# Audio tower on one core: x in rows of six tokens, attention weights issued by GpSimd, and the two halves of y summed by one VectorE instruction

## The chip, the cores and the metric

The kernel runs on one core of one Trainium2 chip. The time is the device time of one execution in microseconds. Three runs of the kernel before took 171.56, 172.51 and 172.75; their median is 172.51.

## What is computed

x is 8 sequences of 750 tokens of 64 numbers. Cut to what matters:

```
out = tanh(tanh(x @ W_in[0] + b) @ W_in[1] + b)          # token mixer, T
out = |core_diag| * out * out
out = tanh(tanh(out @ W_out[1] + b) @ W_out[0] + b)
h   = depthwise conv of out, 15 taps, stride 2           # 375 tokens
h   = h + attention(layernorm(h))    # causal relu attention, A: Wq, Wk, Wv, Wo
x2  = layernorm(h)
top 2 of 16 gates per token, softmax over the two        # gates
moe = sum_e gate_e * (relu(x2 @ w1[e] + b1[e]) @ w2[e] + b2[e])   # in, out
h   = h + layernorm(x2 + moe) * gamma + beta             # F
```

In attention the logits above the diagonal are set to 0, the rest passes a relu and is divided by the row number. All data is float32.

## The kernel before, in words

The eight sequences go in four pairs, g = 0 to 3, with the 64 features of the two sequences of a pair on the 128 partitions. Per pair there is a token mixer stage T, an attention and gating stage A, sixteen experts, and a final stage F. The experts run densely: each expert works on all 375 tokens of both sequences, scaled by the gate, so that a token that did not choose it adds nothing.

Every engine has its own written-out list of steps, the dictionary `plan` (L289 to L329), and walks through it in that order. Nothing is reordered at run time; a step waits on semaphores for its inputs, and everything behind it on the same engine waits with it. A name such as T2.3 is stage T, pair 2, step 3, and the engines that take part in a step have it each in their own list. The steps that matter here:

- S are set-up steps. S0.4 (VectorE, L673) waits for Wq, Wk and Wv and centres them; S0.1 turns Wo (TensorE L886, VectorE L671); S0.2 forms the products Wq Wk and Wv Wo (TensorE L893, L894) and copies them (VectorE L683). S0.5 (L688) takes the filter weights out of `band`, S0.8 (L662) scales a w_out matrix by the core diagonal, S0.10 to S0.13 (L705) subtract the last row of w1 and let SP copy w1 to the other half of the partitions.
- T0.0 is six transposes of x on TensorE (L919), and copies out of PSUM, by VectorE for pair 0 (L713) and by ScalarE for the others (L479). T0.1, T0.2 and T0.3 are products with a tanh on ScalarE after each, T0.2 also a squaring (VectorE L718 for pair 0, ScalarE L476 otherwise), T0.4 is the fourth product with a bias add by VectorE (L734, L727) and a tanh, T0.5 the convolution (L962), T0.6 transposes its result back (L970). T0.6 to T0.8 on VectorE and GpSimd are the statistics of the first layernorm.
- A0.1 is the product with Wq Wk (L980), A0.2 and A0.3 logits (L994), A0.4 the context (L1004), A0.5 the output product (L1010) and on VectorE the residual and the statistics (L768, L641), A0.7 the normalised tokens xa (L782), A0.8 their transposes, A0.9 to A0.11 the choice of the gates, A0.12 the gates to DRAM, from where SP loads them back, spread over partitions, in nine chunks per pair.
- E0.0 to E0.3 (L904) make the gated tokens of the first four experts of pair 0 without that detour. E0.0 on TensorE waits also for the residual `hres` of pair 3, since it uses the same banks.
- in0.0 is the first product of expert 0 of pair 0 (L1064), followed by a relu on ScalarE (L540); out0.0 is its second (L1078), which adds into two PSUM banks of y. gate0.0 is VectorE's product of tokens and gate (L861). b0.0 adds b2.
- F0.0 sums the two halves of y: ScalarE copies one bank to SBUF (L529), VectorE adds the other (L814). F0.1 turns and centres the sum (L1040) in bank z[0], F0.2 is cent_F (L818) and a square on ScalarE, F0.3 the variance and its root (GpSimd L592), F0.6 the output, F0.5 the stores. in1.2 waits for F0.2, out1.0 for F0.0, since they need those banks.
- W0.n is n matmuls of the identity by itself (L874), which keep TensorE's clock up while it waits. The list has 17 of them.

The DMAs of the set-up are issued by SP in the order of L396 to L418: x of pair 0, w_in, w_out, the last rows of w1, x of pair 1, Wq, Wk, Wv, Wo, x of pairs 2 and 3, and then w1 and w2. In `load_x` (L336) a partition holds six tokens of a sequence in a row for pair 0 (one run of 1,536 bytes), but three groups of two tokens for pairs 1 to 3 (runs of 512 bytes), so that a transpose of pairs 1 to 3 gives tokens in order without any stride. For pair 0 the copy at L713 puts them in order.

## Time and profile before

| | |
|---|---|
| median of three runs | 172.51 us |
| the profiled execution's own time | 172.21 us |
| its span, first to last instruction | 170.5 us |
| TensorE busy | 154.3 us (91%) |
| VectorE busy | 102.8 us (60%) |
| ScalarE busy | 90.6 us (53%) |
| GpSimd busy | 27.5 us (16%) |
| mean granted TensorE clock | 0.962 |

The profiled execution is 0.3 us below the median. Busy shares are averages over a start, in which much is waited for, a middle stage where T and A of all pairs run (about 20 to 49 us), and an expert stage to about 160 us. In the profile PE is TensorE's matmuls and PEld its weight loads, DVE is VectorE, ACT ScalarE, POOL GpSimd, SP the sync engine; a q behind a name is the engine's issuing of DMAs. A row of the table by stretch has, after the stretch, its length, the busy time and number of instructions of PE, PEld, DVE, ACT and POOL, then the granted clock, the share of the DMA engines and GB/s. A row of the timeline has start, length, engine, line, operation, output and input, and in brackets the idle time before it with what ended it. A row of the chain of waits has start, length and what the chain went through.

### The profile page before, as it was taken

How to read it: one execution, taken by the hardware profiler on the slowest of the kernel's cores; microseconds unless marked ns; L12 is line 12 of the kernel's file. 1: busy time of each engine (PE TensorE's matmuls, PEld its weight loads, DVE VectorE, ACT ScalarE, POOL GpSimd, SP SyncE). 2: the span in 40 equal slices, each digit the busy share in tenths (PEclk: the TensorE clock that was granted, in tenths of full speed). 3: DMA queues.
4: the chain of work that ended last, by engine and by line, in shares of the span. 5: the costliest groups of instructions: out<-in, count | busy, mean ns of one | idle time of the engine just before them, and what ended most of it. 6: DMA issues, size and time to landing. Idle time of an engine off the chain costs nothing.

```text
span 170.5 us, 4124 instructions
## 1 busy us (share of the span) xinstructions
PE 154.3 (91%) x1550; PEld 89.8 (53%) x1550; DVE 102.8 (60%) x418; ACT 90.6 (53%) x149; POOL 27.5 (16%) x45
## 2 busy tenths in 40 slices
PE   6996999999989999999979999999999999999600
PEld 5875974569935555435424535545544453566400
DVE  0424144689798787913688965789964277540151
ACT  2161259996567346555435564456666656566310
POOL 7950011030033330000033000030300003000030
PEclk9999569999999999999999999999999999999975
DMA  3253488510008940005894023779022699200002
GB/s 98 48 112 105 141 177 145 120 23 2 4 11 201 242 115 0 4 11 142 234 243 117 2 56 74 217 208 235 12 58 79 177 222 244 65 4 0 0 0 45
DMA packets 16792, 17.02 MB, mean 100 GB/s; under 512 B 8418, under 2 KB 12967, under 8 KB 16709
## 3 DMA queue, kind: packets, MB, share of 16 engines
q1 hardware_dynamic: 15609, 16.22, 38.5%
q10 hardware_dynamic: 844, 0.46, 0.9%
...
q14 instruction: 7, 0.06, 0.1%
...
## 4 chain that ended last, share of the span: by engine, by line
PE 64%; issue 16%; ACT 5%; SPq 4%; DMA 3%; DVE 3%; POOL 2%; POOLq 1%; DVEq 0%; ACTq 0%
PE z L1064 19%; PE y L1078 19%; PE a L994 4%; DMA w_in<-in_L_attn_Wv_dram 3%; PE a L1004 3%; PE a L980 2%; ACT buf_a L473 2%; PE z L962 2%; PE a L1025 2%; PE z L1040 2%; PE a L1010 1%; PE a L962 1%; PE z L919 1%; PE z L944 1%; SPq L408 1%
## 5 line engine op out<-in xcount | busy, mean ns | idle before, releaser
L540 ACT ACTIVATE hid<-z 128x750 f32<-128x750 f32 x64 | 50.2, 797 | 32.9 <-PE z L1064 20.5
L1064 PE MATMUL z<-xg,w_s 64*64 64x375 f32 x512 | 55.0, 482 | 1.8 <-issue 1.1
L1078 PE MATMUL y<-hid,w_s 64*64 64x375 f32 x512 | 53.3, 478 | 0.0
L861 DVE TENSOR_TENSOR xg<-xa_t,gate_all 128x375 f32<-128x375 f32 x60 | 31.6, 546 | 18.2 <-DMA gate_all<-gates_dram 10.5
L1078 PEld LDWEIGHTS y<-hid,w_s 64*64 64x64 f32 x512 | 22.0, 132 | 16.9 <-issue 11.7
L1064 PEld LDWEIGHTS z<-xg,w_s 64*64 64x64 f32 x512 | 19.2, 132 | 21.3 <-issue 14.4
L592 POOL TENSOR_TENSOR stat_A<-stat_A,minus_half 125x6 f32<-125x6 f32 x4 | 6.2, 1562 | 56.9 <-DVE stat_A L773 56.9
L592 POOL TENSOR_TENSOR stat_F<-stat_F,minus_half 125x6 f32<-125x6 f32 x4 | 5.8, 1440 | 51.1 <-DVE stat_F L651 51.1
L598 POOL TENSOR_TENSOR stat_t<-stat_t,minus_half 125x6 f32<-125x6 f32 x4 | 5.9, 1486 | 29.2 <-DVE stat_t L740 29.2
L762 DVE SCALAR_TENSOR_TENSOR attn<-a,causal_cap 125x125 f32<-125x125 f32 (+1 forms) x16 | 5.3, 350 | 8.8 <-PE a L994 8.3
L874 PE MATMUL a<-ident 128*128 128x128 f32 x44 | 8.3, 346 | 1.6 <-POOL ident L555 1.6
L874 PEld LDWEIGHTS a<-ident 128*128 128x128 f32 x44 | 7.2, 248 | 2.5 <-POOL ident L555 1.6
L994 PE MATMUL a<-q_t,ut 64*125 64x375 f32 (+2 forms) x48 | 7.2, 405 | 0.0
L814 DVE TENSOR_TENSOR y_t<-y,y_t 128x375 f32<-128x375 f32 x4 | 2.2, 548 | 8.3 <-ACT y_t L529 8.3
L509 ACT ACTIVATE attn<-a 125x250 f32<-125x250 f32 (+1 forms) x16 | 5.1, 328 | 3.0 <-PE a L994 1.9
L768 DVE SCALAR_TENSOR_TENSOR h<-a,stat_t,hres 125x64 f32<-125x64 f32 x24 | 5.0, 276 | 2.5 <-PE a L1010 2.5
L1004 PE MATMUL a<-attn,xv 125*64 125x375 f32 (+2 forms) x48 | 6.0, 382 | 0.0
L833 DVE SCALAR_TENSOR_TENSOR y_out<-scaled,stat_F,h 125x64 f32<-125x64 f32 x24 | 5.0, 279 | 1.4 <-POOL stat_F L592 1.4
L994 PEld LDWEIGHTS a<-q_t,ut 64*125 64x125 f32 x48 | 3.9, 182 | 3.6 <-ACT attn L509 1.8
L438 ACT ACTIVATE csq_F<-cent_F 125x384 f32<-125x384 f32 x4 | 2.1, 523 | 6.5 <-DVE cent_F L818 6.5
L1040 PE MATMUL z<-centring,y_t 128*125 128x128 f32 x24 | 3.6, 287 | 2.1 <-DVE y_t L814 1.3
L1004 PEld LDWEIGHTS a<-attn,xv 125*64 125x64 f32 x48 | 3.1, 136 | 4.3 <-issue 2.5
...
## 6 DMA issues: line engine op xcount, KB each, us to landing
gate_all<-gates_dram SPq DMA_DIRECT2D x54, 187.5 KB, 4.1
x_in<-in_x_dram SPq DMA_DIRECT2D x6, 187.5 KB
...
```

What stands on the lines that cost most here:

```text
L540: act.activation(hid[:, n % HID], z_pair[e % 2][:, :, 0:TO], ACT.Relu).then_inc(hid_ready.sem, 1)
L592: nc.gpsimd.tensor_tensor(stat[k][:, 2, :], stat[k][:, 1, :], minus_half[:], ALU.pow).then_inc(ln_rstd[k].sem, 1)
L598: nc.gpsimd.tensor_tensor(stat_t[g][:, 2, :], stat_t[g][:, 0, :], minus_half[:], ALU.pow).then_inc(ln_rstd["T"].sem, 1)
L762: nc.vector.scalar_tensor_tensor(out=dst, in0=src, scalar=0.0, in1=cap, op0=ALU.max, op1=ALU.min).then_inc(diag_ready.sem, 1)
L861: nc.vector.tensor_tensor(xg[:, n % XG], xa_t[g % 2][:], gate_all[:, e], ALU.mult).then_inc(xg_ready.sem, 1)
L874: mm(a0[:, 0:P], ident[:], ident[:], start=True, stop=True)
L962: ins = mm(conv_banks(g)[0][:, first[c]:stop[c]], by_tile(buf_b[g])[:, c, :], conv_w[:, c % 2, at:at + stop[c] - first[c]], start=c == 0, ...
L994: ins = mm((a0, a1)[b][0:TOK, at:at + (NR - m) * TOK], ut[g][f, m * TOK:(m + 1) * TOK], q_t[f, m * TOK:TO], start=True, stop=True)
L1004: ins = mm(a0[b * D:(b + 1) * D, m * TOK:TO], xv1[g][:, PAIR * m + b, :], attn[:, b, at[m]:at[m] + (NR - m) * TOK], start=m == 0, stop=m = ...
L1040: ins = mm(z[0][0][0:TOK, r * P:(r + 1) * P], y_t[:, 1, r * TOK:(r + 1) * TOK], centring[:], start=True, stop=True)
L1064: ins = mm(z[e % 2][b][q, 0:TO], w1_s[f, e, q], xg[f, n % XG], start=True, stop=True)
L1078: ins = mm(y[h][b * D:(b + 1) * D, 0:TO], w2_s[q, e, :], hid[q, (E * g + e) % HID, b], start=e == 0, stop=e == E - 1)
```

## The change

1. `load_x` loads all pairs as it did pair 0: six tokens in a row, one run of 1,536 bytes per partition. The transposes (L919) of all pairs now write every third column of the bank, so that the tokens stand in order there, and the copy at L713 is contiguous.
2. Wq, Wk, Wv and Wo are loaded from GpSimd's queue, behind its memset of w_tok. On SP's queue x of pair 1 comes ahead of w_out, x of pairs 2 and 3 behind w_out, and then last_row, b1, w1, w1_last, w2.
3. F0.0 is one VectorE reduction over both banks of y; ScalarE's copy and one hand-over go.
4. The lists of TensorE, ScalarE and VectorE are written anew; 7 warming matmuls are left of 17.

Of the lists only the lines that are spoken of are shown.

```diff
--- before.py
+++ after.py
@@ -156,7 +156,7 @@
         xe = [sb(f"xe{i}", [TOK, NJ, D]) for i in range(2)]
         hid = sb("hid", [F, HID, PAIR, TO])
 
-        y_t = sb("y_t", [P, 2, TO])
+        y_t = sb("y_t", [P, TO])
         scaled = sb("scaled", [TOK, NJ, D])
         y_out = sb("y_out", [TOK, NJ, D])
 
@@ -273,7 +273,7 @@
         xg_ready = signal("xg_ready", E)
         hid_ready = signal("hid_ready", E)
         y_added = signal("y_added", E)
-        yt_ready = signal("yt_ready", 2)
+        yt_ready = signal("yt_ready")
         y_turned = signal("y_turned")
         h2_beta_ready = signal("h2_beta_ready")
         y_out_ready = signal("y_out_ready", PAIR)
@@ -288,40 +288,39 @@
 
         plan = {
             "tensor": """
-                T0.0 W0.4 S0.8 T0.1 W0.2 T0.2 W0.5 T0.3 W0.4 T0.4 S0.1 W0.2 T0.5 S0.2 T1.0 T0.6 A0.1 T2.0 T3.0 A0.2
-                T1.1 T2.1 A0.3 T1.2 T3.1 A0.4 T2.2 T1.3 A0.5 T3.2 T2.3 T1.4 T3.3 T2.4 A0.8 T3.4 A0.9 T1.5 T2.5 T3.5
-                A1.1 T1.6 T2.6 T3.6 A0.12 E0.0 E0.1 A1.2 in0.0 E0.2 in0.1 E0.3 A1.3 in0.2 out0.0 out0.1 A1.4 out0.2
...
+                T0.0 S0.8 W0.3 T0.1 W0.3 T0.2 S0.1 T1.0 S0.2 T0.3 T1.1 W0.1 T0.4 T1.2 T0.5 T2.0 T3.0 T0.6 A0.1 T1.3
+                T2.1 A0.2 T1.4 A0.3 T2.2 T3.1 A0.4 T1.5 A0.5 T3.2 T1.6 T2.3 T3.3 T2.4 T3.4 A0.8 A0.9 A1.1 T2.5 T3.5
+                T2.6 T3.6 A0.12 E0.0 A1.2 in0.0 E0.1 A1.3 E0.2 in0.1 E0.3 A1.4 in0.2 out0.0 A1.5 in0.3 out0.1 in0.4
+                out0.2 in0.5 out0.3 b0.0 in0.6 out0.4 A1.8 in0.7 out0.5 A2.1 A1.9 in0.8 out0.6 in0.9 out0.7 in0.10
...
+                out1.9 in1.12 A3.3 out1.10 in1.13 A3.4 out1.11 out1.12 A3.5 in1.14 out1.13 in1.15 out1.14 in2.0
+                out1.15 in2.1 F1.1 A3.8 out2.0 out2.1 in2.2 in2.3 A3.9 in2.4 out2.2 in2.5 out2.3 in2.6 b2.0 out2.4
...
             "scalar": """
-                S0.0 S0.3 T0.1 T0.2 T0.3 T0.4 T0.5 T1.0 T0.6 A0.1 T2.0 T3.0 A0.2 T1.1 T2.1 A0.3 T1.2 T3.1 A0.4 T2.2
-                T1.3 T3.2 T2.3 T3.3 T1.4 A0.8 T2.4 T3.4 A0.10 T1.5 T2.5 T3.5 A1.1 T1.6 T2.6 T3.6 A0.12 E0.0 E0.1
...
+                S0.0 S0.3 T0.1 T0.2 T1.0 T0.3 T1.1 T0.4 T1.2 T0.5 T2.0 T3.0 T0.6 A0.1 T1.3 T2.1 A0.2 A0.3 T1.4 T2.2
+                A0.4 T3.1 T1.5 T3.2 T1.6 T2.3 T3.3 A0.8 T2.4 T3.4 A0.10 A1.1 T2.5 T3.5 T2.6 T3.6 A0.12 E0.0 A1.2
...
             "vector": """
-                T0.0 S0.6 S0.8 T0.2 S0.5 S0.4 T0.4 S0.1 S0.2 S0.14 T0.6 A0.2 T0.8 A0.3 S0.10 S0.11 S0.12 S0.13 A0.5
-                T1.4 A0.7 T2.4 H0.0 T3.4 A0.9 A0.10 A0.11 E0.0 E0.1 T1.6 E0.2 T1.8 E0.3 A1.2 T2.6 A1.3 T2.8 T3.6
-                gate0.4 T3.8 gate0.5 gate0.6 A1.5 gate0.7 gate0.8 A1.7 gate0.9 gate0.10 H1.0 gate0.11 gate0.12 A1.9
-                gate0.13 A1.10 gate0.14 A1.11 gate0.15 A2.2 A2.3 gate1.0 gate1.1 gate1.2 F0.0 A2.5 F0.2 gate1.3
-                A2.7 gate1.4 gate1.5 F0.3 gate1.6 F0.4 A2.9 gate1.7 A2.10 gate1.8 A2.11 gate1.9 F0.6 gate1.10 H2.0
...
+                T0.0 S0.6 S0.4 S0.1 S0.8 T0.2 S0.2 S0.5 T0.4 S0.14 T0.6 A0.2 T0.8 T1.4 A0.3 S0.10 S0.11 S0.12 S0.13
+                A0.5 T1.6 A0.7 T1.8 T2.4 H0.0 T3.4 A0.9 A0.10 A0.11 E0.0 T2.6 E0.1 A1.2 E0.2 T2.8 E0.3 A1.3 T3.6
+                gate0.4 T3.8 gate0.5 gate0.6 A1.5 gate0.7 gate0.8 A1.7 gate0.9 gate0.10 H1.0 gate0.11 A1.9 gate0.12
+                A1.10 gate0.13 A1.11 gate0.14 gate0.15 A2.2 gate1.0 A2.3 gate1.1 F0.0 gate1.2 gate1.3 gate1.4
+                gate1.5 F0.2 F0.4 A2.5 gate1.6 gate1.7 A2.7 gate1.8 gate1.9 F0.3 gate1.10 H2.0 A2.9 gate1.11 A2.10
...
             "gpsimd": """
                 T0.7 A0.6 T1.7 T2.7 T3.7 A1.6 A2.6 F0.3 A3.6 F1.3 F2.3 F3.3""",
             "sync": """
@@ -335,12 +334,6 @@
 
         def load_x(eng, g, b, cuts=(0, TOK)):
             src = x[PAIR * g + b].rearrange("(p c) d -> p c d", c=NT)
-            if g:
-                src = x[PAIR * g + b].rearrange("(c p s) d -> p c s d", c=NR, s=2)
-                for p0, p1 in zip(cuts, cuts[1:]):
-                    dst = x_in[g][p0:p1, b].rearrange("p (c s) d -> p c s d", s=2)
-                    eng.dma_start(dst, src[p0:p1]).then_inc(x_in_ready[g], 32 // (len(cuts) - 1))
-                return
             for p0, p1 in zip(cuts, cuts[1:]):
                 eng.dma_start(x_in[g][p0:p1, b], src[p0:p1]).then_inc(x_in_ready[g], 32 // (len(cuts) - 1))
 
@@ -399,22 +392,19 @@
                 sp.dma_start(w_tok[b * D:(b + 1) * D, 0:2, b * D:(b + 1) * D],
                              w_in.rearrange("n d m -> d n m")).then_inc(ld_in, 16)
             for b in range(PAIR):
+                load_x(sp, 1, b)
+            for b in range(PAIR):
                 sp.dma_start(w_tok[b * D:(b + 1) * D, 2:4, b * D:(b + 1) * D],
                              w_out.rearrange("n d m -> d n m")).then_inc(ld_out, 16)
-            sp.dma_start(last_row[:], w1[:, DX, :]).then_inc(ld_row, 16)
-            for b in range(PAIR):
-                load_x(sp, 1, b)
-            for i, w in enumerate((wq, wk, wv)):
-                sp.dma_start(w_in3[:, i, :], w).then_inc(ld_attn, 16)
-            sp.dma_start(wo_s[:], wo).then_inc(ld_turn, 16)
             for g in (2, 3):
                 for b in range(PAIR):
                     load_x(sp, g, b)
+            sp.dma_start(last_row[:], w1[:, DX, :]).then_inc(ld_row, 16)
+            sp.dma_start(w1_s[DX:D].rearrange("h e f -> h (e f)"), b1.rearrange("e f -> (e f)").unsqueeze(0)).then_inc(ld_b1, 16)
+            sp.dma_start(w1_s[0:DX], w1[:, 0:DX, :].rearrange("e h f -> h e f")).then_inc(ld_w1, 16)
             sp.wait_ge(ld_row, 16)
             sp.dma_start(w1_last[:].rearrange("h e f -> h (e f)"),
                          last_row[:].rearrange("e f -> (e f)").partition_broadcast(DX)).then_inc(ld_w1, 16)
-            sp.dma_start(w1_s[DX:D].rearrange("h e f -> h (e f)"), b1.rearrange("e f -> (e f)").unsqueeze(0)).then_inc(ld_b1, 16)
-            sp.dma_start(w1_s[0:DX], w1[:, 0:DX, :].rearrange("e h f -> h e f")).then_inc(ld_w1, 16)
             sp.dma_start(w2_s[:], w2.rearrange("e f h -> f e h")).then_inc(ld_w2, 16)
             walk("sync", {"S": setup, "A": stage_a, "F": stage_f})
             sp.wait_ge(stored.sem, stored.after(NG - 1, PAIR))
@@ -524,10 +514,7 @@
                     act.copy(gates_t[:], a1[0:NJ * E, 0:TOK]).then_inc(gates_t_ready.sem, 1)
 
             def stage_f(g, s):
-                if s == 0:
-                    act.wait_ge(y_added.sem, y_added.after(g, E))
-                    act.copy(y_t[:, 0], y[0][:, 0:TO]).then_inc(yt_ready.sem, 1)
-                elif s == 2:
+                if s == 2:
                     square("F", g)
                 elif s == 5:
                     store(act, g, 1)
@@ -555,6 +542,9 @@
             nc.gpsimd.affine_select(out=ident[:], in_=ident[:], compare_op=ALU.not_equal, fill=1.0, base=0,
                                     pattern=[[-1, P]], channel_multiplier=1).then_inc(const_pool, 1)
             nc.gpsimd.memset(w_tok[:], 0.0).then_inc(zeroed, 1)
+            for i, w in enumerate((wq, wk, wv)):
+                pool.dma_start(w_in3[:, i, :], w).then_inc(ld_attn, 16)
+            pool.dma_start(wo_s[:], wo).then_inc(ld_turn, 16)
             nc.gpsimd.memset(w_qk[:], 0.0).then_inc(zeroed, 1)
             nc.gpsimd.memset(w_vo[:], 0.0).then_inc(zeroed, 1)
             chain(nc.gpsimd.memset(causal_cap[:], BIG))
@@ -708,9 +698,7 @@
                 if s == 0:
                     for h in range(2):
                         dve.wait_ge(x_turned.sem, x_turned.after(g, h + 1))
-                        dst = buf_a[g][:, halves[h]].rearrange("q (p c) -> q c p", c=NR)
-                        src = banks_of(g)[h][:, 0:HT].rearrange("q (c p) -> q c p", p=TOK)
-                        nc.vector.tensor_copy(dst, src).then_inc(xt_ready.sem, 1)
+                        nc.vector.tensor_copy(buf_a[g][:, halves[h]], banks_of(g)[h][:, 0:HT]).then_inc(xt_ready.sem, 1)
                 elif s == 2:
                     for h in range(2):
                         dve.wait_ge(tanh2.sem, tanh2.after(g, h + 1))
@@ -810,8 +798,7 @@
                 link = chains["F"].at(g)
                 if s == 0:
                     dve.wait_ge(y_added.sem, y_added.after(g, E))
-                    dve.wait_ge(yt_ready.sem, yt_ready.after(g, 1))
-                    nc.vector.tensor_tensor(y_t[:, 1], y[1][:, 0:TO], y_t[:, 0], ALU.add).then_inc(yt_ready.sem, 1)
+                    nc.vector.tensor_reduce(y_t[:], y_pair[:, :, 0:TO].rearrange("p h t -> p t h"), AX.X, ALU.add).then_inc(yt_ready.sem, 1)
                 elif s == 2:
                     dve.wait_ge(y_turned.sem, y_turned.after(g, 1))
 
@@ -916,7 +903,7 @@
                     pe.wait_ge(x_in_ready[g], 32 * PAIR)
                     for b in range(PAIR):
                         for c in range(NR):
-                            ins = nc.tensor.transpose(banks[b][:, c * TOK:(c + 1) * TOK],
+                            ins = nc.tensor.transpose(banks[b][:, c:HT:NR],
                                                       x_in[g][:, b, 2 * c:2 * c + 2, :].rearrange("p s d -> p (s d)"),
                                                       ident[0:TOK, 0:TOK])
                         ins.then_inc(x_turned.sem, 1)
@@ -1035,9 +1022,9 @@
                     if g == 0:
                         pe.wait_ge(centring_ready, 1)
                     pe.wait_ge(hid_ready.sem, min(E * (g + 1) + 1, NG * E))
-                    pe.wait_ge(yt_ready.sem, yt_ready.after(g, 2))
+                    pe.wait_ge(yt_ready.sem, yt_ready.after(g, 1))
                     for r in range(NR):
-                        ins = mm(z[0][0][0:TOK, r * P:(r + 1) * P], y_t[:, 1, r * TOK:(r + 1) * TOK], centring[:],
+                        ins = mm(z[0][0][0:TOK, r * P:(r + 1) * P], y_t[:, r * TOK:(r + 1) * TOK], centring[:],
                                  start=True, stop=True)
                     ins.then_inc(y_turned.sem, 1)
 
@@ -1071,7 +1058,7 @@
                     pe.wait_ge(xe_ready, XE)
                     pe.wait_ge(ld_b2, 16 * PAIR)
                 if g and e == 0:
-                    pe.wait_ge(yt_ready.sem, yt_ready.after(g - 1, 2))
+                    pe.wait_ge(yt_ready.sem, yt_ready.after(g - 1, 1))
                 for h in range(2):
                     q = slice(h * D, (h + 1) * D)
                     for b in range(PAIR):
```

## Rows read from the trace of the kernel before

**Rows 1.** The page, second part: granted clock in 40 slices of 4.26 us.

```profile
PEclk9999569999999999999999999999999999999975
```

**Rows 2.** Table by stretch, two microseconds of the start.

```profile
15.00:16.00 1.00, 0.15 (x1) 0.11 (x1) 0.73 (x3) 0.00 (x0) 0.00 (x0) 1.00 0.36 106
...
18.00:19.00 1.00, 1.00 (x7) 1.00 (x6) 0.00 (x0) 0.00 (x0) 0.00 (x0) 0.50 0.36 109
```

**Rows 3.** Chain of waits, 9 to 46 us.

```profile
9.30 5.91 DMA w_in<-in_L_attn_Wv_dram
...
17.13 2.54 PE a L962 x12
...
20.30 1.44 PE z L919 x6
...
22.39 1.25 PE a L980 x2
23.64 1.00 PE z L919 x6
24.63 0.64 PE y L919 x6
...
43.93 1.34 PE y L962 x12
45.27 0.70 PE a L980 x2
```

**Rows 4.** Timeline, the start.

```profile
1.48 0.53 POOL L557 MEMSET w_tok<- 128x512 f32 x1
...
5.12 1.29 DVE L713 COPY buf_a<-y 128x375 f32<-128x375 f32 x2 [3.93 <-PE y L919]
...
10.32 1.01 DVE L718 TENSOR_TENSOR buf_b<-buf_a 128x376 f32<-128x376 f32 x2 [2.02 <-ACT buf_a L466]
...
10.57 6.48 SPq L342 DMA_DIRECT2D x_in<-in_x_dram  x4
...
13.14 1.53 PE L951 MATMUL y<-w_tok,buf_c 128*125 128x128 f32 x12
...
14.61 0.36 DVE L688 COPY conv_w<-band 125x128 f32<-125x128 f32 x2 [3.27 <-DMA band<-filt_pad]
```

**Rows 5.** Timeline, 25 to 50 us.

```profile
25.20 0.90 PE L994 MATMUL a<-q_t,ut 64*125 64x375 f32 x4
...
29.72 2.49 DVE L705 TENSOR_TENSOR w_s<-w_s,w_last 63x512 f32<-63x512 f32 x4 [0.40 <-DMA w_s<-in_L_ffn_w_dram]
...
33.52 1.24 DVE L768 SCALAR_TENSOR_TENSOR h<-a,stat_t,hres 125x64 f32<-125x64 f32 x6 [1.31 <-PE a L1010]
...
45.20 1.03 DVE L849 TENSOR_TENSOR xe<-xa,gates 125x384 f32<-125x384 f32 x2
...
47.76 0.83 PE L904 MATMUL y<-ident,xe 125*128 125x125 f32 x6 [0.71 <-ACT hres L494]
...
49.34 0.86 PE L1064 MATMUL z<-xg,w_s 64*64 64x375 f32 x8
```

**Rows 6.** DMA issues: KB each, median us from issue to landing.

```profile
x_in<-in_x_dram SPq DMA_DIRECT2D x6, 187.5 KB
...
beta_b<-in_L_ffn_beta_dram POOLq DMA_DIRECT2D x1, 31.2 KB, 5.5
```

**Rows 7.** Table by stretch, and chain of waits, expert stage.

```profile
84.00:110.00 26.00, 24.29 (x248) 12.00 (x252) 20.17 (x86) 13.40 (x24) 3.12 (x2) 1.00 0.49 124
...
86.58 1.06 issue
```

**Rows 8.** Timeline of the last y sum; and line L727.

```profile
160.18 0.47 ACT L529 COPY y_t<-y 128x375 f32<-128x375 f32 x1 [1.09 <-PE y L1078]
...
160.75 0.55 DVE L814 TENSOR_TENSOR y_t<-y,y_t 128x375 f32<-128x375 f32 x1 [7.59 <-ACT y_t L529]
...
L727 DVE TENSOR_TENSOR buf_b<-z,bias_last x2: 951/951/951, 36.8 to 39.1; 125x768 f32<-125x768 f32 x2
```

More of the change, by code:

```diff
@@ L296, in audio_tower @@
-                in0.14 in0.15 A2.4 out0.14 out0.15 A2.5 in1.0 in1.1 F0.1 out1.0 out1.1 in1.2 in1.3 A2.8 in1.4
-                out1.2 A2.9 A3.1 in1.5 in1.6 out1.3 b1.0 in1.7 out1.4 in1.8 out1.5 out1.6 A2.12 in1.9 A3.2 in1.10
-                out1.7 A3.3 in1.11 in1.12 out1.8 A3.4 in1.13 out1.9 A3.5 out1.10 in1.14 out1.11 in1.15 out1.12
-                out1.13 out1.14 out1.15 in2.0 A3.8 in2.1 F1.1 A3.9 out2.0 in2.2 in2.3 out2.1 in2.4 out2.2 in2.5
-                out2.3 b2.0 in2.6 out2.4 A3.12 in2.7 out2.5 in2.8 out2.6 in2.9 out2.7 in2.10 out2.8 in2.11 out2.9
@@ new lines, in audio_tower @@
+                T2.1 A0.2 T1.4 A0.3 T2.2 T3.1 A0.4 T1.5 A0.5 T3.2 T1.6 T2.3 T3.3 T2.4 T3.4 A0.8 A0.9 A1.1 T2.5 T3.5
+                T2.6 T3.6 A0.12 E0.0 A1.2 in0.0 E0.1 A1.3 E0.2 in0.1 E0.3 A1.4 in0.2 out0.0 A1.5 in0.3 out0.1 in0.4
+                out0.2 in0.5 out0.3 b0.0 in0.6 out0.4 A1.8 in0.7 out0.5 A2.1 A1.9 in0.8 out0.6 in0.9 out0.7 in0.10
+                out0.8 in0.11 out0.9 in0.12 A1.12 out0.10 in0.13 A2.2 out0.11 out0.12 in0.14 out0.13 in0.15 out0.14
+                A2.3 out0.15 in1.0 A2.4 in1.1 F0.1 A2.5 out1.0 in1.2 in1.3 out1.1 in1.4 out1.2 in1.5 out1.3 b1.0
@@ new lines, in audio_tower @@
+                in1.6 A2.8 out1.4 in1.7 A2.9 A3.1 out1.5 in1.8 out1.6 in1.9 out1.7 in1.10 out1.8 A2.12 in1.11 A3.2
+                out1.9 in1.12 A3.3 out1.10 in1.13 A3.4 out1.11 out1.12 A3.5 in1.14 out1.13 in1.15 out1.14 in2.0
+                out1.15 in2.1 F1.1 A3.8 out2.0 out2.1 in2.2 in2.3 A3.9 in2.4 out2.2 in2.5 out2.3 in2.6 b2.0 out2.4
+                in2.7 out2.5 in2.8 A3.12 out2.6 in2.9 out2.7 in2.10 out2.8 in2.11 out2.9 in2.12 out2.10 in2.13
+                out2.11 in2.14 out2.12 in2.15 out2.13 out2.14 out2.15 in3.0 in3.1 F2.1 out3.0 out3.1 in3.2 in3.3
```

30 lines of the change are left out of this document (13 added, 17 removed).

## The prediction

> **What bounds the kernel now.** I read the page first: TensorE is busy 91% of the span, VectorE and ScalarE under 61%, and the chain of waits that ended last is mostly TensorE. So a microsecond is worth something only if TensorE does useful work in it that it now does later. The granted clock [rows 1] comes next, because a busy TensorE at half speed looks like a bound TensorE: there is one dip, in slices 5 and 6, about 17 to 25 us. The table by microsecond [rows 2] shows what stands ahead of it: TensorE is busy 0.15 us of the one from 15 to 16, and at 18 it runs at 0.50, the lower level of 1.2 GHz. The start of the chain [rows 3] gives the cause. The last attention weight, Wv, is issued at 9.30 and lands 5.91 later, at 15.2; VectorE stands at step S0.4 for it, the bias add T0.4 waits behind, and the convolution of pair 0 (T0.5, L962) starts only at 17.13. All that follows runs at half speed: that convolution takes 2.54 us for 12 matmuls, against 1.34 for 12 of pair 3 at full clock, and the same product A0.1 (L980) takes 1.25 against 0.70. At 24.6 the clock is back: six transposes take 0.64 where six took 1.00 a microsecond before.
>
> From there to the first expert step in0.0 at 49.34 [rows 5] TensorE has little idle time, and from in0.0 to the end it has some: of the 26 us from 84 to 110 it is busy 24.29, and the chain names 1.06 us of bare waiting at 86.58 [rows 7].
>
> **Part 1: loads.** SP now issues the loads of pair 1 right after w_in, not behind w_out and last_row, and the loads of pairs 2 and 3 before all of w1. Wq, Wk, Wv and Wo leave SP for POOL, behind the memset of w_tok, which starts at 1.48 and takes 0.53 [rows 4], so they are issued between about 2.0 and 4.3, at some 0.55 an issue. The nearest price is POOL's own slowest load in the trace, beta with 5.5 us to landing [rows 6]: Wv issued at 3.5 to 3.8 is then there by 9.3, the others by 9.8. Bounds: as fast as 3 us (6.8), or still as late as now (15.2, rival D). POOL's memsets, gate loads and their landings shift by about 2.3 us; nobody needs them before S0.14 and H0.0, so I take 0, with 0.3 if S0.14 is late. w_out, now queued behind pair 1, is needed for S0.8 at about 10.4.
>
> A row of six tokens has the same bytes. The x loads of pairs 1 to 3 (six of 187.5 KB, 1.15 MB) run at 109 GB/s [rows 2, 6]; at that rate they take 10.6 us. Starting 2 us after their issue at 3.4 they end at 16, where they now end near 19; pair 1 is in by 9. If the three times longer runs move faster, the more so; I take no gain from them. SP, which stood 6.48 us issuing the last four [rows 4], comes to w1 earlier.
>
> **Part 2: order at the start.** Now by the new list. T0.0: the two VectorE copies turn contiguous on both sides. They take 1.29 together where the two squarings of the same width without stride take 1.01 [rows 4], so −0.2. TensorE loses ten of 17 warming matmuls, which covered waits and cost nothing. VectorE does S0.4 (0.7) and S0.1 (0.2) ahead of S0.8 and of the squaring T0.2, so that squaring starts at about 10.8 instead of 10.32, and T0.3, 0.4 later. In between TensorE does S0.1, T1.0 and S0.2. T1.1 stands ahead of T0.4, which starts at about 13.5 instead of 13.14 and ends at 15.0; T1.2 fills the next 0.8. The filter band still lands at 14.6 (L688) and no longer has S0.4 between it and T0.4. So T0.5 starts at about 16.1, not 17.13: 1.0 earlier. TensorE's only gap is then some 0.3 us, where 2.4 held 0.9 of work, so I let the clock stay at 1.0.
>
> The sum up to the end of T3.0, 25.27 in the trace [rows 3]: T0.5 earlier 1.0; T0.5 at full clock 2.54 − 1.34 = 1.2; S0.2 (0.63, from 19.67 to 20.30) and T1.0 (1.44) already done, 2.07; A0.1 1.25 − 0.70 = 0.55; T2.0 1.00 − 0.64 = 0.36; T0.6 (21.75 to 22.39) some 0.2. That is 5.4: TensorE stands at 19.9 where it stood at 25.3, and has T1.1 and T1.2 behind it too, 0.8 each as in0.0 of the same shape [rows 5]. If TensorE alone set the pace, in0.0 would come 5.4 + 1.6 = 7.0 earlier. But the attention chain of pair 0 is a pace of its own. A0.2 now starts at 25.20; in the new order T1.3 and T2.1 stand before it, so it starts at about 19.9 + 1.7 = 21.6, 3.6 earlier. From A0.2 to the gated tokens of E0 (45.20) are 20.0 us, then E0.0 waits until 47.76 for the residual of pair 3 [rows 5]. That last wait shrinks as TensorE has less left, by at most 2.5. The chain thus gives 3.6 to 6.1, TensorE 7.0. I take **5.3** for in0.0.
>
> On this chain sits w1: VectorE's first subtraction of S0.10 starts at 29.72, just after its load, and four of them precede h2 (A0.5) at 33.52 [rows 5]. With x out of the way about 3 us earlier I put w1's landing at 24 to 27; VectorE gets to it near 25. I cost it at nothing, and its cover is thin (rival B).
>
> **Part 3: transposes with stride.** For pairs 0 to 3 a transpose now writes every third column of a bank: 24 instructions. No row of before shows a strided PSUM write. Below: 0 (the engine streams as many columns). Above: three times the 0.64 of six [rows 3], +1.3 a pair, 5.1 in all. The nearest row is VectorE's strided write, 1.29 against 1.01, a quarter more: 0.16 a pair, **+0.5** in all. The Trainium skill (SBUF — State Buffer, Door 1: The DMA port swizzle) says that PSUM has 8-byte lines and that any non-contiguous access to it "significantly slows down matmuls". That speaks against this change; it gives no figure, and no row here shows it. By that rule the sum would be rival C's.
>
> **Part 4: the y sum.** Per pair one ScalarE copy (0.47), a hand-over of 0.10 and a VectorE add (0.55), 1.12 us in a row [rows 8], become one reduction over 750 elements. The nearest row is VectorE's add over 768 elements in two banks, 0.95, so 0.93; from below 0.8, and twice that, 1.9, if hopping between banks costs double. It is on the path at the end: **−0.2**, with +0.8 as the upper bound. In the middle the copy leaves ScalarE, 1.9 us in all, off the path; VectorE gains 1.5 of work, with room (60% busy). One new risk: F1.1 now comes after in2.1 alone (0.63) behind out1.15, less than the reduction, so TensorE may stand 0.4 there.
>
> **Part 5: order in the expert phase.** Of the 1.7 us that TensorE loses between 84 and 110, 1.06 are F0: cent_F (F0.2) stands on VectorE behind the whole of A2.5, and in1.2 waits for it. The new list puts four gates, F0.2 and F0.4 ahead of A2.5. I take −1.7 for the stretch, +0.4 for F1.1: **−1.3**. Below: −2.2; above: 0.
>
> **The sum.** −5.3 + 0.5 − 0.2 − 1.3, and −0.2 for the copies of T0.0, which is eaten by the squaring's delay: −6.3. The profiled execution took 172.21, 0.3 below the median of three, 172.51. 172.2 − 6.3 = 165.9; carried to the median, **166.2**; I say 166.0.
>
> **Rivals.**
> A, the clock falls anyway (13%). The x transposes of T1.0 replace warming matmuls. Then T0.5, T0.6, A0.1 and T2.0 keep their slow durations (1.2 + 0.2 + 0.55 + 0.36) and the steps behind add about 0.7: 3.0 later, 169.0. For it: ten matmuls of warming go. Against: the recovery at 24 falls among transposes [rows 3]. The skill (TensorE: Matmul & The Clock Gate, Part 4: PE-mode transpose) says that transposes in that mode do not count as busy for the clock; in this trace the clock came back while T1.0, T0.6, A0.1 and T2.0 ran, of which only A0.1 is no transpose, so I weigh it low.
> B, w1 is late (10%). If it lands at 29.7 as now, A0.5 comes at 32.4 against 33.5 and the lead is 1.1 to 3, not 5.3: 168.5 to 170.4, say 169.5. Against: 3 us of queue are freed.
> C, strided writes at three times the cost (10%): +4.6 beyond my 0.5, of which T0.0's and T1.0's lie partly in waits, 3.5: 169.5.
> D, slower (5%): the weights are no earlier. S0.4 now stands ahead of the squaring T0.2 in VectorE's order, so from a landing at about 10 every microsecond later delays everything. At 15.2 the squaring starts at 16.1 and not at 10.8, 5.3 later, TensorE idles there and the clock falls (3.0): 166.0 + 8.3 = 174.3. It outweighs the gain from a landing near 14. For it: POOL's loads share engines with x. Against: its slowest load takes 5.5.
> E, the lead is spent later (4%): in0.0 is earlier, but the gate chunks come no faster and the new expert order loses its 1.3: within 1%, 171.5.
>
> My own forecast holds 58%. **Range:** 163.8 (chain at 6.1, TensorE's stalls at −2.2) to 170.6, which takes in A, B and C. About 1% is what a measurement here can tell from no change: faster by more 0.88, the same 0.06 (E and the edge of B), slower 0.06 (D and what I do not foresee).
>
> **What would show it.** Right: no dip of the clock after 14 us; T0.5 at 16.1; A0.2 near 21.6; in0.0 near 44; y sum near 0.93; less than 0.7 idle on TensorE around F0. Wrong: S0.4 waiting past 10 for its load (D); VectorE standing at S0.10 (B); six transposes over 1 us at full clock (C); a clock at 0.5 after 16 (A); F0 or F1 with a stall of over 1 us.

## The result, and the profile after

The changed kernel is slower. Its median is 175.07 us (10 runs, 172.71 to 176.01), that of the kernel before, run beside it, 171.40 (10 runs): a ratio of 1.015, with a 95% interval of 1.009 to 1.022. The ratios leave out executions over 1.5% above the fastest of their kernel, so they are not the quotients of the medians. The prediction said 166.0 us, with a range of 163.8 to 170.6. The profiled execution took 174.51 us, its span is 172.5. Below, "lead" is how early in0.0, the first expert product, starts, and "stage" is the time from there to the end of the span.

The page of the changed kernel: engines, and granted clock in 40 slices.

```profile
PE 151.4 (88%) x1530; PEld 86.2 (50%) x1530; DVE 104.1 (60%) x418; ACT 89.0 (52%) x145; POOL 29.7 (17%) x49
...
PEclk9999879999999999999999999999999999999985
```

TensorE's share fell from 91% to 88%, and the dip of the clock is still there, in the same two slices but shallower: 8 and 7 where [rows 1] has 5 and 6. The chain of waits shows what ends last at the start (start, duration, what):

```profile
4.78 4.14 DMA filt_pad<-filt_row
...
8.94 8.83 DMA band<-filt_pad
...
19.45 1.99 PE a L949 x12
```

The chain no longer goes through Wv [rows 3]. It goes through the filter: the write of `filt_pad` takes 4.14 us to land, then `band` 8.83, and T0.5 (now L949) starts at 19.45 where it started at 17.13. The timeline of the same stretch (start, duration, engine, line; in brackets the idle time before and what ended it):

```profile
3.44 1.11 SPq L338 DMA_DIRECT2D x_in<-in_x_dram  x2
...
7.02 0.34 DVE L664 TENSOR_REDUCE w_sum<-w_in 64x3 f32<-64x192 f32 x1
...
8.94 0.26 ACTq L439 DMA_DIRECT2D band<-filt_pad  x1
9.24 0.58 ACT L456 ACTIVATE buf_b<-y,vec_cols 128x376 f32<-128x376 f32 x1 [3.16 <-PE z L922]
...
11.27 0.86 PE L906 MATMUL z<-ident,x_in 125*128 125x125 f32 x6
...
17.80 0.36 DVE L678 COPY conv_w<-band 125x128 f32<-125x128 f32 x2 [4.24 <-DMA band<-filt_pad]
18.19 1.02 DVE L722 TENSOR_TENSOR buf_b<-y,bias_last 125x384 f32<-125x384 f32 x2
```

The attention weights are no longer an issue: VectorE starts S0.4 at 7.02. Pair 1 is in by 11.27, where T1.0 runs. But x of pair 1 is issued at 3.44, ahead of the last `filt_pad` write at 4.78. ScalarE waits for that write in S0.3 and holds up the tanh of T0.1 with it, until 9.24 (the product that this tanh reads, y, was done about a microsecond earlier; the label in the bracket names z, the other half). The band then lands at 17.8, and VectorE stands 4.24 us for it with the bias adds of T0.4 (L722) behind. Two lines of the table by microsecond (busy time of PE, PEld, DVE, ACT, POOL; then clock, DMA share, GB/s) show the cost:

```profile
17.00:18.00 1.00, 0.00 (x0) 0.00 (x0) 0.20 (x2) 0.00 (x0) 0.00 (x0) 1.00 0.33 125
...
21.00:22.00 1.00, 1.00 (x7) 1.00 (x7) 0.00 (x0) 0.94 (x2) 0.00 (x0) 0.50 0.76 176
```

TensorE is idle for 2.77 us before T0.5, and from 20.3 the clock is at 0.50, the level of 1.2 GHz, for 3.4 us (6.8 before). The work that was moved ahead (T1.0, S0.2, T1.1, T1.2, all done by 16.7) just pays for the late T0.5. The lead is gone: in0.0 starts at 49.60, against 49.34 [rows 5].

The stage then takes 122.9 us instead of 121.1. TensorE's idle time from in0.0 up to the last y sum adds up to 4.7 us, against 2.5 before. Four places hold 4.4 of it, here from the timeline and the waits:

```profile
64.52 0.54 PE L1003 MATMUL a<-ident,xa 125*128 125x125 f32 x3 [1.49 <-DVE xa L770]
...
87.54 1.49 PE L1051 MATMUL z<-xg,w_s 64*64 64x375 f32 x16 [0.58 <-issue]
...
116.06 0.89 PE L1027 MATMUL z<-centring,y_t 128*125 128x128 f32 x6 [0.86 <-DVE y_t L801]
...
141.05 0.89 PE L1027 MATMUL z<-centring,y_t 128*125 128x128 f32 x6 [1.47 <-DVE y_t L801]
```

```profile
DVE xg L848 <- DMA gate_all<-gates_dram: 17.2, 10, 3.9
```

The stall at F0 fell from 1.7 (TensorE's idle time between 84 and 92 us before) to 0.58. In its place TensorE waits 1.49 at A1.8, 0.86 at F1.1 and 1.47 at F2.1. VectorE waits 17.2 us in all for the gate chunks that come through device memory, against 10.5 before. The chain of waits at F2 says how that reaches TensorE:

```profile
135.35 3.67 DMA gate_all<-gates_dram
...
139.51 0.54 DVE xg L848
140.06 0.86 DVE y_t L801
140.91 0.14 issue
141.05 0.91 PE z L1027 x6
```

The chunk holds the gates of experts 2 and 3 of pair 3. VectorE stands at gate3.2 for it, and F2.0, the y sum, comes behind gate3.2 and gate3.3 in VectorE's list:

```profile
139.05 1.01 DVE L848 TENSOR_TENSOR xg<-xa_t,gate_all 128x375 f32<-128x375 f32 x2 [2.02 <-DMA gate_all<-gates_dram]
139.97 0.93 DVE L801 TENSOR_REDUCE y_t<-y 128x375 f32<-128x750 f32 x1
```

At A1.8 it is the same pattern, one step longer: the gates were written at 49.2 with 3.45 us to landing, the chunk landed at 58.8, and the layernorm A1.5 stands behind gate0.6.

Both orders, gate3.2 and gate3.3 ahead of F2.0 and gate0.6 ahead of A1.5, stand in VectorE's list of before as well. What the new lists changed is the timing around them. TensorE comes to A1.8 right behind out0.4, where it did out0.5, out0.6, in0.7 and in0.8 first. And the gates of pair 3 are made later. The copy out of PSUM that comes just before their write to device memory, in the kernel before and in the changed one:

```profile
124.57 0.26 ACT L524 COPY gates_t<-a 96x125 f32<-96x125 f32 x1
...
128.01 0.25 ACT L514 COPY gates_t<-a 96x125 f32<-96x125 f32 x1
```

That is 75.2 us behind in0.0 before and 78.4 after.

### The profile page after: what moved, and what is told of

It reads as the page before. It is cut to its first block, busy times and chain, and to the rows that moved or that the text cites. A ratio compares the mean times of both kernels' runs of the same rounds, so it can differ in the third digit from the quotient of the medians.

```text
span 172.5 us, 4076 instructions
## 1 busy us (share of the span) xinstructions
PE 151.4 (88%) x1530; PEld 86.2 (50%) x1530; DVE 104.1 (60%) x418; ACT 89.0 (52%) x145; POOL 29.7 (17%) x49
## 4 chain that ended last, share of the span: by engine, by line
PE 26%; DMA 23%; issue 17%; DVE 16%; SPq 7%; ACT 4%; POOL 3%; ACTq 2%; POOLq 1%; DVEq 0%
DMA gate_all<-gates_dram 10%; DMA gates_dram<-gates_t 5%; DMA band<-filt_pad 5%; PE z L1051 5%; SPq L374 4%; PE y L1065 4%; DVE xg L848 3%; DMA filt_pad<-filt_row 2%; SPq L358 2%; DVE h L756 2%; POOL stat_A L582 2%; PE z L938 2%; PE z L949 2%; DVE halves_A L631 2%; DVE y_out L820 1%
## 5 line engine op out<-in xcount | busy, mean ns | idle before, releaser
L1051 PE MATMUL z<-xg,w_s 64*64 64x375 f32 x512 | 58.8, 480 | 0.9 <-issue 0.6
L1065 PE MATMUL y<-hid,w_s 64*64 64x375 f32 x512 | 57.4, 480 | 0.0
L848 DVE TENSOR_TENSOR xg<-xa_t,gate_all 128x375 f32<-128x375 f32 x60 | 32.0, 547 | 25.5 <-DMA gate_all<-gates_dram 17.2
L1051 PEld LDWEIGHTS z<-xg,w_s 64*64 64x64 f32 x512 | 21.5, 132 | 19.8 <-issue 15.1
L1065 PEld LDWEIGHTS y<-hid,w_s 64*64 64x64 f32 x512 | 21.2, 132 | 18.9 <-issue 13.1
L801 DVE TENSOR_REDUCE y_t<-y 128x375 f32<-128x750 f32 x4 | 3.7, 932 | 6.4 <-PE y L1065 6.4
L861 PE MATMUL a<-ident 128*128 128x128 f32 x24 | 6.2, 426 | 1.6 <-POOL ident L542 1.6
L631 DVE BATCH_NORM_STATS2 halves_T<-hres 125x6 f32<-125x64 f32 x24 | 3.4, 212 | 6.0 <-ACT hres L484 5.9
L861 PEld LDWEIGHTS a<-ident 128*128 128x128 f32 x24 | 5.2, 315 | 2.7 <-POOL ident L542 1.6
L1027 PEld LDWEIGHTS z<-centring,y_t 128*125 128x125 f32 x24 | 2.9, 187 | 5.9 <-issue 3.8
```

What stands on the lines that cost most here:

```text
L631: ins = nc.vector.bn_stats(out=halves_of[k][:, j, :], in_=src[:, j, :])
L848: nc.vector.tensor_tensor(xg[:, n % XG], xa_t[g % 2][:], gate_all[:, e], ALU.mult).then_inc(xg_ready.sem, 1)
L861: mm(a0[:, 0:P], ident[:], ident[:], start=True, stop=True)
L1027: ins = mm(z[0][0][0:TOK, r * P:(r + 1) * P], y_t[:, r * TOK:(r + 1) * TOK], centring[:], start=True, stop=True)
L1051: ins = mm(z[e % 2][b][q, 0:TO], w1_s[f, e, q], xg[f, n % XG], start=True, stop=True)
L1065: ins = mm(y[h][b * D:(b + 1) * D, 0:TO], w2_s[q, e, :], hid[q, (E * g + e) % HID, b], start=e == 0, stop=e == E - 1)
```

## Experiments

Each ratio is against the kernel before, with its 95% interval. Each edit says whether it starts from the changed kernel or from the one before.

**Is the band the late load?** The changed kernel, with the band's load in two DMAs:

```diff
-act.dma_start(band[:, 0:BANDW], shifts).then_inc(ld_band, 16)
+act.dma_start(band[0:112, 0:BANDW], bass.AP(filt_pad, 0, [[1, 112], [1, BANDW]])).then_inc(ld_band, 16)
+act.dma_start(band[112:125, 0:BANDW], bass.AP(filt_pad, 112, [[1, 13], [1, BANDW]])).then_inc(ld_band, 16)
```

> The changed kernel, but the filter band is loaded as 112 and 13 partitions instead of 125 at once, so that it is spread over more DMA engines; nothing else. Theory 'start': the band lands at 14.5 or before instead of 17.8, T0.5 starts near 16, in0.0 comes 3 to 5 us earlier than 49.6, and the time falls by as much: ratio to before 0.985 to 0.995. Theory 'lists': in0.0 comes earlier, but most of it is kept from the end only if the gates come as much earlier; the expert stage still takes 2 us more than before: ratio 0.99 to 1.00. If the lead at in0.0 is there and the ratio stays above 1.005, something in the expert stage takes it back.

Measured: 0.996 (0.991 to 0.9999). Timeline:

```profile
16.06 0.36 DVE L678 COPY conv_w<-band 125x128 f32<-125x128 f32 x2 [1.78 <-DMA band<-filt_pad]
...
17.71 1.52 PE L949 MATMUL a<-conv_w,buf_b 125*128 125x122 f32 x12 [0.30 <-ACT buf_b L477]
...
19.07 0.81 PE L906 MATMUL z<-ident,x_in 125*128 125x125 f32 x6
```

The band is used 1.7 us earlier, TensorE waits 0.30 instead of 2.77, the clock does not fall before the end of the span, and in0.0 comes at 46.2, 3.4 earlier. Band and T0.5 (17.71) are still later than the 14.5 and 16 expected. The same computation thus goes from 1.5% slower to level with the kernel before or barely faster: the late band is the cause of most of the lost lead, shown by taking part of its lateness away. Two limits: the profiled execution, 169.36 us, is the shortest of twelve, and four of the twelve, from 172.45 to 177.22, had a mean granted clock of 0.958 to 0.973, like the changed kernel's own; none of these four was profiled. The stage in this profile is 121.1, as short as before, with the new lists.

**Is it x in front of it?** The changed kernel, with the x loads of pairs 1 to 3 in 112 and 13 partitions instead, the band in one piece:

```diff
-load_x(sp, 1, b)
+load_x(sp, 1, b, (0, 112, TOK))
...
-load_x(sp, g, b)
+load_x(sp, g, b, (0, 112, TOK))
```

> The changed kernel, but x of pairs 1 to 3 is loaded as 112 and 13 partitions, as x of pair 0 is already. Theory 'start' (x of 125 partitions keeps few DMA engines busy for 10 us, and the band shares them): x is in by about 10 us instead of 16, the band lands before 13, w1 comes earlier, T0.5 at 16; ratio to before 0.98 to 0.99. If the band is late for another reason (its source in DRAM is written late), it stays after 14 and the ratio above 0.995.

Measured: 0.988 (0.980 to 0.996). Table by microsecond, and timeline:

```profile
9.00:10.00 1.00, 1.00 (x11) 0.73 (x7) 0.22 (x1) 0.94 (x2) 1.00 (x3) 1.00 0.92 269
...
11.22 0.16 DVE L654 SCALAR_TENSOR_TENSOR core_abs<-vec_cols 128x1 f32<-128x1 f32 x1 [1.64 <-DMA w_tok<-in_L_tok_W_out_dram]
```

The DMA share is 0.92 at 269 GB/s, where x in one piece stays near 0.36 and 109 GB/s [rows 2]. The band, itself unchanged, is no longer waited for: it is issued at 6.8 instead of 8.9, and VectorE copies it without a wait at 13.3, so that it took at most 6.5 us instead of 8.8. So x in one piece held back both the issue and the transfer of the band. The next load in line is now late: w_out, queued behind pair 1, holds VectorE for 1.64, TensorE is idle from 10.5 to 12.3 and the clock falls there, before T0.5, for 3.4 us. T0.5 starts at 17.8 and not at 16, in0.0 is at 46.4, the stage 121.9.

w_out ahead of pair 1, on top of that:

```diff
-for b in range(PAIR): load_x(sp, 1, b, (0, 112, TOK))
 for b in range(PAIR): sp.dma_start(w_tok[...], w_out...)
+for b in range(PAIR): load_x(sp, 1, b, (0, 112, TOK))
```

> The changed kernel with x of pairs 1 to 3 loaded as 112 and 13 partitions, and w_out ahead of x of pair 1 on SP. In the run with the split alone VectorE stood 1.6 us at the core scaling for w_out (landed 11.2) and the clock fell from 12.3 to 15.7. If that wait cost it the start: w_out lands by 8.5, no clock at 0.5 before the end, T0.5 at 15.5 to 16, in0.0 at 44 to 45 instead of 46.4, ratio 0.975 to 0.985. If not, in0.0 stays above 46 and the ratio at 0.988.

Measured: 0.983 (0.976 to 0.990), in0.0 at 46.4 again, the stage 121.8. The interval overlaps that of the run before it. The clock stays up and the ratio is in the range expected, but in0.0 is not at 44 to 45: T1.0 now waits 1.1 us for x, and T0.4, behind it, is no earlier.

**Is SP's new order to blame?** The changed kernel, with SP's order of before (the order of the loads, shortened):

```diff
-x(pair 1), w_out, x(pairs 2, 3), last_row, b1, w1, w1_last
+w_out, last_row, x(pair 1), x(pairs 2, 3), w1_last, b1, w1
```

> The changed kernel with SP's loads in the order of before (w_out, last_row, x of pair 1, x of pairs 2 and 3, then w1); the attention weights stay on GpSimd's queue. Theory 'SP order' (x issued 2.5 us earlier on SP lies in the way of ScalarE's writes of filt_pad and of the band behind them): ScalarE's wait for filt_pad ends near 8.1 again, T0.1 starts its tanh before 8.6, the band lands at 14.6 to 15.7, T0.5 starts 2 us earlier than 19.4, ratio 0.99 to 1.00. Rival 'long runs' (the 1,536-byte runs themselves take the engines from the band): the band still lands after 17, ratio above 1.01.

Measured: 1.014 (1.009 to 1.019), in0.0 at 49.5, the stage 123.1. Timeline:

```profile
14.40 1.19 PE L906 MATMUL z<-ident,x_in 125*128 125x125 f32 x6 [4.05 <-DMA x_in<-in_x_dram]
```

The band is issued at 6.4 instead of 8.9, so that part of the reading holds; when it lands can't be read here, since VectorE comes to it only at 17.1, without a wait. But the new list has T1.0 ahead of T0.3 on TensorE, and with x late it waits 4.05 us there. Lists and load order must go together: here x is late for a list that expects it early, in the changed kernel the band.

**Are the lists to blame?** The changed kernel, with the instruction lists of before (SP's order stays new; the start of TensorE's list):

```diff
-T0.0 S0.8 W0.3 T0.1 W0.3 T0.2 S0.1 T1.0 S0.2 T0.3 T1.1 W0.1 T0.4 T1.2 T0.5 ...
+T0.0 W0.4 S0.8 T0.1 W0.2 T0.2 W0.5 T0.3 W0.4 T0.4 S0.1 W0.2 T0.5 S0.2 T1.0 ...
```

> The changed kernel with the three step lists of the kernel before (without the four F0 steps of ScalarE). Theory 'lists' (the new lists put the gates of pairs 1 to 3 later and lose some 2.5 us in the expert stage): the loss goes away, ratio to before 0.985 to 1.00, and the gates of pair 3 (copy of gates_t) stand near 124.5 again, not at 128. Theory 'start' (the filter band comes 3.2 us later because of the loads, and that is the whole loss): ratio 1.01 to 1.02, T0.5 at 19 or later, everything after it shifted by the same amount.

Measured: 1.026 (1.020 to 1.032), above the ranges of both theories. The new loads with the old lists are worse still: the band is used at 18.9, S0.4 is behind it in VectorE's old list and starts at 19.1, in0.0 is at 51.6. The stage takes 121.5, against 122.9 with the new lists, and the gates of pair 3 are copied 75.7 us behind in0.0 instead of 78.4.

**The weights on GpSimd alone**, in the kernel before:

```diff
-sp.dma_start(w_in3[:, i, :], w); sp.dma_start(wo_s[:], wo)
+pool.dma_start(w_in3[:, i, :], w); pool.dma_start(wo_s[:], wo)
```

> The kernel before with one part of the change: Wq, Wk, Wv and Wo loaded from GpSimd's queue behind its memset of w_tok. All else, the lists too, as before. If the wait for Wv held T0.4 back at 15.2, T0.5 now starts when the band is there (14.6), near 16.2 instead of 17.1, and the clock may or may not fall; ratio 0.985 to 0.995. If the band takes over as the late one (lands after 15), T0.5 does not move and the ratio is 1.00.

Measured: 1.006 (1.001 to 1.010). Timeline:

```profile
15.72 0.36 DVE L688 COPY conv_w<-band 125x128 f32<-125x128 f32 x2 [4.24 <-DMA band<-filt_pad]
16.00 0.34 DVE L674 TENSOR_REDUCE w_sum<-w_in 64x3 f32<-64x192 f32 x1
```

The band, 14.61 in [rows 4], is used at 15.72; x of pairs 2 and 3 now follows pair 1 without the weights between, and runs beside it. S0.4 stands behind the band, and T0.5 starts at 17.89: early weights alone buy nothing.

**The rows of six tokens alone**, with the strided transposes, in the kernel before:

```diff
-src = x[...].rearrange("(c p s) d -> p c s d", c=NR, s=2)
+src = x[...].rearrange("(p c) d -> p c d", c=NT)
...
-nc.tensor.transpose(banks[b][:, c * TOK:(c + 1) * TOK], ...)
+nc.tensor.transpose(banks[b][:, c:HT:NR], ...)
```

> The kernel before with one part of the change: x of all pairs in rows of six tokens, transposes of every third column, contiguous copies for pair 0. Orders, lists and queues as before. Rival 'long runs': the band lands at 16 to 18 instead of 14.6 and the ratio is 1.01 to 1.02. Theory 'SP order': the band lands at 14.6 to 15.2, ratio 0.998 to 1.005. Either way: six transposes at full clock take 0.8 us as before if strided PSUM writes are free, over 1.2 if not.

Measured: 0.988 (0.984 to 0.993). Timeline:

```profile
9.85 3.05 SPq L339 DMA_DIRECT2D x_in<-in_x_dram  x4
...
14.77 0.36 DVE L682 COPY conv_w<-band 125x128 f32<-125x128 f32 x2 [3.20 <-DMA band<-filt_pad]
...
18.77 0.86 PE L911 MATMUL z<-ident,x_in 125*128 125x125 f32 x6
```

This part alone makes the kernel 1.2% faster. SP is done with the four issues in 3.05 us instead of 6.48 [rows 4], Wv is issued at 8.56 instead of 9.30, TensorE is idle for 1.14 instead of 1.57 between T0.4 and T0.5, and the clock stays up. in0.0 is at 47.9. That the shorter issues are the reason is argued from this order of events; no run changed them alone. A stride of three columns in the PSUM write costs nothing that can be seen: six transposes take 0.86 here.

**The y sum alone**, in the kernel before:

```diff
-act.copy(y_t[:, 0], y[0]); nc.vector.tensor_tensor(y_t[:, 1], y[1], y_t[:, 0], ALU.add)
+nc.vector.tensor_reduce(y_t[:], y_pair[:, :, 0:TO].rearrange("p h t -> p t h"), AX.X, ALU.add)
```

> The kernel before with one part of the change: the y sum as one VectorE reduction, ScalarE's copy dropped; everything else as before. Forecast of the prediction: 0.93 us instead of 1.12, so 0.2 us less at the end, and no new stall with the lists of before, where F1.1 has in2.0 and in2.1 as cover: ratio 0.995 to 1.002. If the reduction does harm by itself, F1.1 or F2.1 waits over 0.5 us for VectorE and the ratio is above 1.003.

Measured: 1.000 (0.996 to 1.004). Forecast and measured agree; the 0.2 at the end is below what can be told.

**What do the gates cost each list?** Both kernels, with gate chunks and rows read from a fixed part of x, so that nothing waits for the gates:

```diff
-sp.dma_start(gate_all..., gates_dram[g, b, e0:e1].partition_broadcast(D))
+sp.dma_start(gate_all..., fixed[b][e0:e1].partition_broadcast(D))
```

Before:

> The kernel before, with the gate chunks and gate rows read from fixed places of x instead of the gates written to DRAM, so that SP loads them as soon as their buffers are free and never waits for the gates (the gates are still made and written; the experts are scaled by wrong numbers). Theory 'gate path' (the way of the gates through DRAM holds back the expert stage): the stage from in0.0 to the end, 121.2 us in the profile of before, falls by 2 us or more. Theory 'TensorE' (the stage is TensorE's own work plus hand-overs at F): it falls by less than 1 us.

After:

> The changed kernel with the same edit: chunks and rows of the gates read from fixed places of x, no wait for the gates. Theory 'gate path': VectorE no longer stands at gate3.3 with F2.0 behind it, the wait of 1.5 us at F2.1 goes, and the stage from in0.0 to the end falls from 122.9 to the same value as with the lists of before. Theory 'lists': F1.1 still waits 0.8 us for the reduction of y, whatever the gates do, and the stage stays 1 us above that of the lists of before.

Measured: 0.994 (0.991 to 0.998) and 1.003 (0.999 to 1.006). The stage takes 120.1 us with the lists of before and 119.0 with the new ones. So with free gates the new order and y sum are 1.1 better, of the forecast 1.5 for both; with real gates the old lists pay 1.0 for them and the new ones 3.9. That is where the forecast of the expert stage was lost. Each of the four figures is of one profiled execution, and the last varies. The stage is 121.1 to 121.5 in the six profiles with the lists of before and real gates, and 121.1, 121.8, 121.9, 122.9 and 123.1 in the five with the new lists as they are, so these pay 2.1 to 4.1. The copy of the gates of pair 3 comes 75.2 to 75.7 us behind in0.0 in the first six, and 77.0 to 78.5 in the five: the gates are later under the new lists in every profile. (The ratio of the second run, 1.003, also carries a later start: in0.0 is at 51.7, with the band used at 18.6.)

**Two places mended in the new lists**, on top of the split x and w_out first:

```diff
-... out1.14 in2.0 out1.15 in2.1 F1.1 ...
+... out1.14 out1.15 in2.0 in2.1 F1.1 ...
...
-... gate3.2 gate3.3 F2.0 ...
+... gate3.2 F2.0 gate3.3 ...
```

> The kernel with the split x and w_out first, and two places of the new lists changed: TensorE does out1.15 ahead of in2.0 (so that the reduction of y has two experts' products as cover before F1.1), and VectorE does F2.0 ahead of gate3.3, whose gate chunk comes late. Theory 'lists' (these two places cost 0.8 and 1.0 to 1.7 us of idle TensorE, where the lists of before lose nothing and 0.3): expert stage 1.2 to 2 us shorter than in the run with the lists unchanged, ratio lower by 0.007 to 0.012. Rival (the gate chunks' way through DRAM sets the pace, and TensorE waits for them elsewhere): idle time turns up at another place, ratio the same within 0.003.

Measured: 0.981 (0.975 to 0.988), not told apart from the run without the mending. F1 and F2 shrank to 0.34 and 0.51, but 0.97 stands at A1.8, 1.02 at a gate at 77 and 0.48 at 84. The stage is 122.7. The idle time moved; it was not a matter of two places. The edit in VectorE's list also did less than was meant: gate3.2 and gate3.3 come in one chunk, and F2.0 still stands behind gate3.2, which waits 0.91 for it in this trace. F2.0 was spared one gate product of 0.55, not the chunk.

**The parts that proved good, with the lists they were good with**: lists and SP's order of before, weights on GpSimd, rows of six tokens, y sum in one instruction, x and band in 112 and 13 partitions.

> A combination: lists and SP order of before, x in rows of six tokens and the y reduction, attention weights on GpSimd's queue, and both x of pairs 1 to 3 and the filter band loaded as 112 and 13 partitions. If the band and the weights are all that T0.5 waits for: band in by 13.5, weights at 7, T0.5 at 15 to 15.7 with no fall of the clock, in0.0 near 46.5, expert stage 121 as with these lists, ratio 0.975 to 0.985, better than the changed kernel by 3%. If the band is late again, T0.5 stays near 17 and the ratio at 0.988, that of x in rows alone.

Measured: **0.975 (0.971 to 0.979)**, a median of 168.58 us against 172.72 for the kernel before beside it, faster than both kernels. Timeline:

```profile
13.47 0.36 DVE L679 COPY conv_w<-band 125x128 f32<-125x128 f32 x2 [1.87 <-DMA band<-filt_pad]
13.75 0.34 DVE L665 TENSOR_REDUCE w_sum<-w_in 64x3 f32<-64x192 f32 x1
...
15.65 1.52 PE L950 MATMUL a<-conv_w,buf_b 125*128 125x122 f32 x12
```

T0.5 follows without a wait at 15.65, in0.0 comes at 45.1, and the stage takes 121.5, near the 121.1 of before. It has the old lists, and the earliest in0.0 of any run.

## Why the prediction was wrong

Point by point, in its own order.

**What bounds the kernel** was read right: late data before T0.5, then half clock. But the chain [rows 3] names one late load, Wv, and the band stood right beside it, used at 14.61 after a wait of 3.27 [rows 4]. I took the smaller lateness as a constant. The working also took the fall of the clock for a fixed part of the kernel before. Of 63 executions timed beside the experiments, 26 had a mean granted clock of 0.972 to 0.987, not about 0.96 as the profiled one, and in each set their median was 1.1 to 2.1 us below that of the rest. None of them was profiled, but a mean of 0.98 leaves no room for 6.8 us at half clock. Some of the gain at full clock was thus there already in four executions of ten.

**Part 1, loads.** The weights were earlier than forecast (7.0, not 9.3). Pair 1 was there when T1.0 came to it, at 11.27, without a wait. A term is missing for what x does to other loads: the issues that I moved ahead were counted for their own landing alone.

**Part 2 holds the step that failed**: "The filter band still lands at 14.6". It was used at 17.8. T0.5 came at 19.45 instead of 16.1, 3.3 late, and the band was 3.2 late. With the band in time T0.5 would have come at about 16.6, not 16.1: T0.4 started at 14.38 instead of 13.5 (the tanh of T0.1 had been held up by the write of `filt_pad`), and T0.5 follows T0.4 by 2.2 us in the two runs with x split, where the band is no limit. The clock fell, which goes with the 1.3 more that passed between T0.5 and A0.2 (6.8 us; with the band split, at full clock, 5.1). A0.2 thus came at 26.2 instead of 21.6, 4.6 late. The other 1.0 of the lead is a second, smaller fault: from A0.2 to in0.0 are 24.1 us before and 23.4 after, 23.4 also with the band split, and I had written 22.4, since I let the wait for the residual of pair 3 shrink by 1.7 where it gave 0.7. Together 5.6: 49.6, not 44.0. With the band split, and still 1.5 later than 14.6, in0.0 is at 46.2 in the one profile: of the 5.3 forecast 3.1 were there.

**Part 3**, +0.5, was 0 (0.80 to 0.86 for six transposes at full clock, in four kernels). The Trainium skill's sentence (SBUF — State Buffer, Door 1: The DMA port swizzle), that non-contiguous access to PSUM slows matmuls down, is not borne out for a write of 125 columns with a stride of three. What I did not price is what the rows are for: I took "no gain" from the longer runs, and of the three parts tried alone they are the only one that makes the kernel faster. All six executions of that run had a clock of 0.979 or more; their median, 170.02, is also 0.9% below the 171.63 of those executions of the kernel before beside it that kept their clock, so the clock is not all of the gain.

**Part 4** was right: 0.93 us an instruction, measured 0.932 in a mean of four, −0.2 at the end (TensorE waits 1.15 there, 1.33 before).

**Part 5** is the second step that failed, in sign: −1.3 forecast for the lists and −0.2 for the sum at the end, +1.8 measured in this profile and 0 to +2.0 in the five with the new lists. The half that I looked at came as said: the stall at F0 went from 1.7 to 0.58. F1.1 was named as a risk of 0.4 and took 0.86. Not priced was when the gates of the next pairs are made. VectorE's list has always had work behind gates that come through device memory, F2.0 behind gate3.2 and A1.5 behind gate0.6, and lends that work the lateness of their DMA. The new order makes the gates of pair 3 later, 78.4 us behind in0.0 instead of 75.2, and brings TensorE to A1.8 with less work ahead of it, so that the same lateness now reaches TensorE. The two runs with free gates show that the gates are the difference, 3.9 against 1.0.

The sum closes: 5.6 of lead and 3.3 of stage, less 0.5 for the transposes, and 0.3 more outside the span, are 8.7, against 174.5 − 165.9 = 8.6.

**Rivals.** A (the clock falls anyway) happened, but with the late band and not for the missing warming products alone: with the band split the clock stays up under the same list in the profiled execution, and 8 of the 12 executions had a mean clock of 0.977 or more. B (w1 late) did not: VectorE starts S0.10 at 30.26 without a wait. C (strided writes) did not. D, slower, had the right form (a load that stands ahead of others in a list) and the wrong load. E was right in its second half, the new order losing its gain to the gates. None had both the band and the gates. (The lower end of the range, 163.8, also needs the transposes at no cost, which its words leave out: 166.0 − 0.8 − 0.9 is 164.3.)

**Left open.** That `filt_pad`'s write is slow because x of pair 1 is issued ahead of it is inferred. With x whole and ahead of it the band was issued at 8.9 to 9.6 (four profiles); under the new lists with x split or behind it, at 6.4 to 6.8 (four); in the six others, where ScalarE's old list comes to it later, at 7.9 to 8.2. No run changed that write alone. The 3.45 us for the first gate write (1.48 in the five other profiles of the new lists with real gates) is seen in one profile only. The new lists were never run with all loads of before, so their effect at the start is not told apart from that of the loads. Of the best kernel's gain the two splits, the weights on GpSimd and the rows were not separated.
